# Expert tiles written out, PE's pieces of the pipeline put in front of the value products, and one gather moved to the setup stage

## The edit

Three parts. The tiles of the expert stage are all written out, and PE reads a tile's expert number from memory once a tile (in the loop, the first tile of a round read its own number too). In the tail, `slot_end` stands ahead of `mix` in each slot on PE; the other engines keep their order. The eight indirect transfers that gather the second batch's expert results are issued by POOL at the end of the setup stage in place of the start of the tail stage.

```diff
-            def tiles(eng, step):
-                step(0, 0, True)
-                step(1, 1, True)
-                fours = (NJ - 4) // 4
-                if fours:
-                    with eng.Fori(0, fours) as m:
-                        for k in range(4):
-                            step(4 * m + (2 + k), k % 2, k == 0)
-                for j in range(2 + 4 * fours, NJ):
-                    step(j, j % 2, True)
+            def tiles(step):
+                for j in range(NJ):
+                    step(j, j % 2, j == 0)
...
             pool.wait_ge(moe_added, 4)
+            for i in range(QT):
+                for k in range(2):
+                    pool.indirect_dma_start(out=got[:, i, k, :], out_offset=None, in_=ys,
+                                            in_offset=bass.IndirectOffsetOnAxis(ap=dest[:, k, QT + i:QT + i + 1], axis=0)
+                                            ).then_inc(gathered, 16)
...
                     if p == 3 and exists(b, g):
                         project_v(b, g)
+                    slot_end(b, QT * g + p)
                     if exists(*last):
                         mix(*last, p)
-                    slot_end(b, QT * g + p)
...
             inverse_root(N1, 0)
-            for i in range(QT):
-                gather(1, i)
             for m in range(2):
                 rope(0, 0, m)
```

More of the change, by code:

```diff
@@ L853, in step @@
                     sp.dma_start(rows[:, r, :, :], xs_t[j]).then_inc(loaded[r], 16)
-                tiles(sp, step)
+                tiles(step)
             @block.gpsimd
@@ L865, in step @@
                                            h_hi[:, r, 2 * hf:2 * hf + 2, :], ALU.subtract).then_inc(h_lo_done, 1)
-                tiles(pool, step)
+                tiles(step)
             @block.tensor
@@ L918, in _ @@
                 hide(0, 0, expert(0))
-                tiles(pe, step)
+                tiles(step)
             @block.scalar
@@ L958, in _ @@
                 hide(0, 0)
-                tiles(act, step)
+                tiles(step)
                 for r in range(2):
@@ L985, in _ @@
                 hide(0, 0)
-                tiles(dve, step)
+                tiles(step)
     return ys
```

## What the kernel has to compute

```python
x = layernorm(x + attention0(x))                 # softmax over the 4 heads of a token
logits = x @ router_w.T + router_b               # 8 experts, each token goes to 2
gates = softmax(top2(logits))
x = layernorm(x + sum(gate_e * down_e(silu(gate_e(x)) * up_e(x))))
q, k, v = split(x @ qkv_w.T)                     # 16 heads of 64
q, k = rope(q), rope(k)
p = softmax(q @ k.T / 8 - p_h * log1p(a_h * |i - j|))
x = layernorm(x + (p @ v) @ out_w.T)
h = silu(fp4(x) @ fp4(w_gate).T) * (fp4(x) @ fp4(w_up).T)    # fp4: quantized in blocks of 16
x = layernorm(x + fp4(h) @ fp4(w_down).T)
```

## The kernel as it stood

| what | before |
|---|---|
| median of 3 runs | 3202.62 us |
| profiled execution: time | 3209.09 us |
| profiled execution: span | 3207.4 us |
| PE busy | 2719.6 us (85%) |
| DVE busy | 2112.3 us (66%) |
| POOL busy | 2022.3 us (63%) |
| ACT busy | 1932.8 us (60%) |
| PE's share of the chain that ended last | 59% |
| expert tiles, on PE | about 735 to 1062 us |
| setup stage | about 1062 to 1112 us |
| tail stage | from about 1112 us |

### Profiler output for the unedited kernel

The page is one execution under the profiler, slowest core; times in us unless marked ns, Lnnn a source line. Parts: engine busy times, 40 slices in busy tenths (PEclk is TensorE's granted clock), DMA queues, the critical chain, the costliest instruction groups (busy, mean ns, idle before and its releaser), DMA issues.

```text
span 3207.4 us, 63895 instructions
## 1 busy us (share of the span) xinstructions
PE 2719.6 (85%) x19037; PEld 1488.8 (46%) x19038; DVE 2112.3 (66%) x5348; ACT 1932.8 (60%) x4505; POOL 2022.3 (63%) x2001
## 2 busy tenths in 40 slices
PE   1999943008999389999999999999999999999994
PEld 1333322007888235555555555555555555555552
DVE  5799996003333556777777777777776777777762
ACT  1444412005666567777777777777777777777761
POOL 0011110774445488888888888888888888888742
PEclk8898965559999689999999999999999999999995
DMA  4000015111211222222222122222122222221210
GB/s 119 1 1 0 0 33 218 52 50 52 59 56 56 63 57 68 58 63 65 57 57 64 53 67 61 59 64 64 51 64 58 60 67 56 61 64 51 56 41 7
DMA packets 163894, 180.61 MB, mean 56 GB/s; under 512 B 38129, under 2 KB 101553, under 8 KB 162353
## 3 DMA queue, kind: packets, MB, share of 16 engines
q1 hardware_dynamic: 135856, 151.22, 16.6%
q0 software_dynamic: 8192, 16.79, 2.0%
q10 hardware_dynamic: 19584, 9.44, 1.0%
HBM read 74.04 MB, written 36.18 MB: 34 GB/s over the span
## 4 chain that ended last, share of the span: by engine, by line
PE 59%; POOL 3%; issue 1%; ACT 1%; DVE 1%; DMA 1%; SPq 0%; ACTq 0%; POOLq 0%; DVEq 0%
PE a_turned L1339 15%; PE a_mixed L1351 15%; PE a_score L1329 11%; PE a_work L1301 3%; PE a_work L93 2%; PE a_work L95 2%; PE a_work L94 2%; PE tl_side L1373 2%; PE tl_side L1404 1%; PE tl_side L1410 1%; PE tl_side L1366 1%; DMA a_qk_sw<-a_qk 1%; POOL a_qk_lo L1874 0%; POOL a_qk L1868 0%; POOL a_qk L1865 0%
## 5 line engine op out<-in xcount | busy, mean ns | idle before, releaser
L1602 DVE CUSTOM_DVE_ANT_0 a_score<-a_score,a_bias 128x512 f32<-128x512 f32 x1024 | 689.4, 715 | 322.5 <-PE a_score L1329 320.4
L1479 ACT ACTIVATE a_prob<-a_score,a_neg_max 128x512 f32<-128x512 f32 x1024 | 692.0, 685 | 26.8 <-DVE a_neg_max L1602 24.0
L1339 PE MATMUL a_turned<-ident,a_prob 128*128 128x128 f32 x4096 | 560.2, 280 | 0.0
L1488 ACT ACTIVATE a_pT<-a_turned 128x512 f32<-128x512 f32 x512 | 305.8, 597 | 420.4 <-PE a_turned L1339 418.1
L1351 PE MATMUL a_mixed<-a_pT,a_v 128*64 128x512 f32 x2048 | 551.9, 617 | 1.8 <-DVE a_attT L1628 1.6
L1339 PEld LDWEIGHTS a_turned<-ident,a_prob 128*128 128x128 f32 x4096 | 439.2, 141 | 217.5 <-issue 208.9
L1874 POOL TENSOR_TENSOR a_qk_lo<-a_qk,a_qk_hi 128x512 f16<-128x512 f32 x256 | 296.7, 1159 | 237.1 <-ACT a_qk_hi L1495 233.9
L1612 DVE COPY a_pT<-a_turned 128x512 f32<-128x512 f32 x512 | 351.4, 686 | 0.7 <-PE a_turned L1339 0.7
L1865 POOL TENSOR_TENSOR a_qk<-a_qk,a_cc 128x512 f32<-128x512 f32 x256 | 326.7, 1276 | 22.8 <-DMA a_qk_sw<-a_qk 22.3
L1868 POOL TENSOR_TENSOR a_qk<-a_qk,a_qk_sw 128x512 f32<-128x512 f32 x256 | 325.5, 1272 | 20.1
L1866 POOL TENSOR_TENSOR a_qk_sw<-a_qk_sw,a_ss 128x512 f32<-128x512 f32 x256 | 326.7, 1276 | 0.0
(11 more groups left out here) (308 smaller groups left out, 6266.5 us busy)
## 6 DMA issues: line engine op xcount, KB each, us to landing
a_qk_sw<-a_qk SPq DMA_DIRECT2D x1024, 64.0 KB
a_rden_bc<-a_rden_rows SPq DMA_DIRECT2D x256, 128.0 KB
moe_rows<-moe_zero SPq DMA_DIRECT2D x9, 1024.0 KB, 12.1
moe_in<-moe_rows SPq DMA_DIRECT2D x72, 128.0 KB, 2.1
moe_results<-moe_res ACTq DMA_DIRECT2D x72, 128.0 KB, 2.0
a_rden_rows<-a_rden_T SPq DMA_DIRECT2D x512, 1.0 KB
ld_stage<-in_xT_dram SPq DMA_DIRECT2D x16, 256.0 KB, 3.1
x_rows<-x_tok SPq DMA_DIRECT2D x16, 256.0 KB, 2.3
```

The source lines that it names most:

```text
L1339: mm = pe.transpose(turned[h][:, c, :], prob[:, p % 2, h, c * P:(c + 1) * P], ident[:, :])
L1479: act.activation(prob[:, p % 2, h, :], score[(2 * n + h) % 3][:, :], ACT.Exp, bias=neg_max[:, p, h:h + 1], scale=-1.0, accum_out=sums[:, g ...
L1488: act.activation(pT[:, g % 2, 0, :, p * P:(p + 1) * P], turned[0][:, :, :], ACT.Copy).then_inc(pT0_done, 1)
L1602: dve.tensor_tensor_reduce(out=bank[:, :], in0=bank[:, :], in1=bias[:, 2 * g + h, j:j + S], scale=-UNSCALE, scalar=BIG, op0=ALU.add, op1=A ...
```

## Measured

Faster: a run takes 2.1% less time than it did.

The changed kernel takes 3134.09 us (median of 4 runs, 3132.76 to 3135.31), the kernel before 3203.43 us beside it (4 runs). The ratio is 0.9786, with a 95% interval of 0.9774 to 0.9798: 69.3 us less, where 19 had been forecast.

What follows compares the result with a forecast made beforehand. PE was taken to bound the kernel in both stages that the change touches. From 3202.6 us, less 18.5 (tiles), 0.5 (gather) and 0 (order), it forecast 3184 us, with 3178 to 3194 us for 8 times in 10.

Steps and rivals of the forecast that it cites:

- the same instructions in another order take the same time: Tail, order of PE's pieces: PE is busy 999.83 of 1000 us, so the new order should give nothing, 0 us.
- the expert tiles: Expert stage: written out, PE loses the loop's edge, 1.1 us a round over 17 rounds; stage ends about 18.5 us sooner.
- the gather: Start of tail: POOL is freed of eight issues but still waits for the swapped queries; perhaps 0.5 us won.
- The feared other side: Tail: pieces reach waits 1.08 us earlier; without slack 15 batches lose 32 us, about 3216 us; chance of slower 0.04.

## Afterwards

### Why the prediction was wrong, and what the time went to

**The main cause: PE changes the shape of its array less often.** Each slot of the tail runs scores on half the array's rows, turns, projections and pieces of the pipeline on the full array, and value products on half its columns. With a piece behind the value products a slot has four changes between these shapes, with the piece ahead of them three. At a change the weights of the next group are not loaded under the matmuls of the last one: their load was seen to start only 0.15 us after the last projection's matmul began, against at once where the shape stays. One change less was worth 0.169 us a piece, 40.0 us for the 237 pieces of the steady tail (the changed kernel against itself with the pieces put back). Putting the pieces back behind the value products, with all else of the change kept, brought the time from 3134.1 to 3179.4 us. With value products of full width, which make no change of shape against the pieces, the two orders took 3075.0 and 3073.0 us. With the projections moved behind the value products, so that each slot had one change more and no instruction was added, the kernel took 3211.7 us, some 7 us of the rise being a new wait. The page TensorEngine Tiling (Array Packing) of the Trainium skill, under Key Properties, states that a change of tiling mode drains the engine; the late weight loads agree. One change more or less moved a slot by 0.08 to 0.28 us here, by what stands on both sides.

**The step that failed: "the same instructions in another order take the same time".** It was drawn from PE being busy 999.83 of 1000 us in the tail. That reading holds for waits on other engines, of which there were nearly none, and it is why no wait could be won. But the matmuls in the trace last longer than their spacing (0.22 us each, 0.06 us apart in a projection of 128 columns), so a matmul's row runs on over the gap at a change of shape and the gap counts as busy: after the change PE was busy 1000.00 of 1000 us and did 6,933 matmuls where it had done 6,760. The prediction gave this part of the change 0 us; it brought 45.3 us of the 69.3. That the kernel would get faster was forecast from the expert tiles and the gather, which brought the other 23.8 us.

**The expert tiles: right mechanism, too small a term.** The loop's edge on PE, the jump and a second read of an expert number, was forecast at 1.1 us a round, 18.5 us in all. The idle time read from the trace was right, but a gap between modelled ends is not the whole cost: from the start of a tile's result to the next turn an edge took 1.27 us more than a tile of the changed kernel, and the loop's other tiles 0.1 us more. The stage fell from 341.4 us to 312.5 us in the changed kernel, and to 312.9 to 315.8 us in further kernels with the same tiles; with the pieces put back behind the value products, what was left of the change, tiles and gather together, was worth 23.8 us. With PE alone written out and the loops kept on the other four engines the kernel took 3138.9 us, so the edge was PE's.

The larger part of the edge was the second read: it held PE's sequencer for 0.75 us, the jump for 0.50 us. By these figures an estimate is 15 us for the 20 reads that fell away and 8.5 us for 17 rounds of jump instructions. No run takes away one of the two alone. The page Runtime: NRT & Kernel Launch of the Trainium skill, under Instruction fetch mechanics, says that a taken branch to outside the fetched window waits for a fetch; in this trace PE's 16 taken branches lasted 0.22 us and the one that left the loop 0.08 us, with the next instruction 0.06 us behind, so at most 0.14 us a round could be such a wait. In the loop's other tiles the sequencer also ran two instructions on the loop's count ahead of each turn, 68 of each kind, that the changed kernel does not have; that they are the 0.1 us is not shown.

**The gather: right in what it waits for.** 0.5 us was forecast, from POOL waiting for the swapped queries either way. The start of the tail got 0.3 us shorter, POOL's idle time ahead of its first rope went from 0.77 to 10.41 us, still for that transfer, and the setup stage took 0.3 us longer: nothing in sum. No run moved the gather alone, so its own worth is not shown.

**The feared other side did not come.** Pieces that meet their waits a slot's value products earlier, 1.08 us, could have made PE wait; in the changed kernel the profile lists no wait of PE in the steady tail.

### What to carry to other kernels

Where PE's matmuls use different parts of the array (half rows, half columns, all of it), count the changes of shape in the steady loop, put groups of one shape next to each other, and price a change from the trace by the start of the next group's weight load. A PE that is busy all the time can still be made faster: compare matmuls done per stretch, or start to start of a repeated group, not busy shares. A hardware loop on an engine that sets the pace costs that engine its edge on every round, and writing out that engine alone can be enough. Look first at what stands at the edge: here more than half of it was a second read of a number, 0.75 us, against 0.50 us for the jump. Carrying the number over the edge in place of reading it again was not run.

### What the runs showed of the hardware that was not expected

Two half-column products side by side were no faster than one full-width product of the same length: from the value products' first matmul to that of the scores, with one change of shape in either case, it took 1.01 us with the pair and 0.96 us with the wide one. And a change of shape costs by what surrounds it: moving the projections behind the value products added 0.08 us to slots with a `down` piece, 0.2 us to slots with `turn_xq` and the output projection and 0.28 us to slots with `up_rows` and the output projection, for one change more in each. Reading one number from memory held PE's sequencer for 0.75 us, half as much again as the 0.50 us of the jump at the loop's edge.
